# Attention and ternary feed-forward block on Trainium2: weight codes in 2-byte words, GpSimd takes the normalization

### What does this kernel compute?

```python
def reference(x, w_in, b_in, w_out, b_out, w_gate, w_up, w_down):   # x: (8, 2048, 1024)
    xn = layernorm(x)
    return x + attn(xn) + ffn(xn)

# attn: 16 heads of 64, ALiBi bias, causal
    q, k, v = split(xn @ w_in + b_in)
    out = softmax(q @ k.T / 8 + alibi_bias) @ v
    return out @ w_out + b_out

# ffn, INNER = 4096: act_quant rounds each token to 127 levels of its absolute maximum,
# weight_quant rounds a whole matrix to {-1, 0, 1} times its mean absolute value
    def bitlinear(x, w): return act_quant(x) @ weight_quant(w).T
    return bitlinear(silu(bitlinear(x, w_gate)) * bitlinear(x, w_up), w_down)
```

### What does the change do?

Weight codes, fp8, are transposed and stored as 2-byte words in place of 4-byte words, four chunks of weights to one store; an activation tile is quantized with one contiguous instruction in place of two strided ones. The input of the down product has six buffers, where it had two. GpSimd does the product of the softmax normalization, and it subtracts the rounding constant in the layernorm loop. In attention VectorE takes a step's mask after the scores of the next step in the list. The sums of absolute values write over their input.

```diff
@@ attn_order
                     if key in PLAN[(head(s, loc), qh)]:
                         order.append(("score", s, qh, loc) + key)
+                        scored.append(("mask", s, qh, loc) + key)
...
+                while scored and scored[0][4:] != key or scored and scored[0][1:3] != (s, qh):
+                    order.append(scored.pop(0))
                 if si >= 3:
                     pv(s, qh, keys[si - 3])
+            order += scored
+            scored = []
...
             if i < 15:
-                first = max(now, norm[-1][0] - 12.0 if norm else 0.0)
-                norm += [(first + 10.0, ("nrec", i)), (first + 10.0, ("nbc", i)),
-                         (first + 22.0, ("nmul", i, 0)), (first + 23.0, ("nmul", i, 1))]
+                first = max(now, norm[-1][0] if norm else 0.0)
+                norm.append((first + 8.0, ("nrec", i)))
@@ memory
-        self.nq = b(PB + 128, 1024)
+        self.nq = [b(PB + 128 + 1024 * i, 1024) for i in range(2)]
-        self.n2T = [b(OU + 4096 * i, 4096) for i in range(2)]
+        self.n2T = [b(OU + 4096 * i, 4096) for i in range(2)] + [b(X + 4096 * i, 4096) for i in range(4)]
@@ sync, for each tile s of the down product
-                e.wait_ge(self.d["d_n2s0"], 16 * (s + 1))
-                e.wait_ge(self.d["d_n2s1"], 16 * (s + 1))
-                if s >= 2:
-                    e.wait_ge(self.pe["pe_down"], 2 * (s - 1))
...
+                if s < 6:
+                    self.sp_n2T(e, s)
...
+                if s == 5:
+                    for ahead in (6, 7, 8):
+                        self.sp_n2T(e, ahead)
+                elif s > 5 and s + 3 < NT:
+                    self.sp_n2T(e, s + 3)
@@ sp_codes
-        for done in range(self.stored, upto):
-            w, c = divmod(done, 32)
-            e.wait_ge(self.dve["dve_code"], done + 1)
-            e.dma_start(out=self.wdst[w][c],
-                        in_=self.wqm[done % 4].bitcast(I32)).then_inc(self.d["d_code%d" % (done % 4)], 16)
+        for g in range(self.stored // 4, upto // 4):
+            w, c = divmod(g, 8)
+            e.wait_ge(self.dve["dve_code"], 4 * g + 4)
+            e.dma_start(out=self.wdst[w][c], in_=self.wqm[g % 2]).then_inc(self.d["d_code%d" % (g % 2)], 16)
@@ act_abs
-        e.activation(out=self.junk, in_=self.wqb[n % NB], func=AF.Abs,
+        e.activation(out=self.wqb[n % NB], in_=self.wqb[n % NB], func=AF.Abs,
@@ vector, layernorm loop, i >= 2, t = i - 2
-                e.wait_ge(self.act["act_y"], t + 1)
-                if t >= 1:
-                    e.wait_ge(self.dve["dve_nb"], t)
-                for h in range(2):
-                    own.inc(e.tensor_scalar(out=self.nq.rearrange("t (c h p l) -> t h c p l", c=2, h=2, l=2)[:, h],
-                                            in0=self.xt[t % 4].rearrange("t (c p h l) -> t h c p l", c=2, h=2, l=2)[:, h],
-                                            scalar1=MAGIC, scalar2=None, op0=ALU.subtract))
-                own.settled(e)
+                e.wait_ge(self.gp["gp_nq"], t + 1)
                 if t >= 2:
                     e.wait_ge(self.d["d_n%d" % (t % 2)], 16 * (t // 2))
-                e.transpose(out=self.nb[t % 2].bitcast(I32), in_=self.nq.bitcast(I32)).then_inc(self.dve["dve_nb"], 1)
+                e.transpose(out=self.nb[t % 2].bitcast(I32), in_=self.nq[t % 2].bitcast(I32)).then_inc(self.dve["dve_nb"], 1)
@@ vector, attention
-            if ev[0] == "score":
+            if ev[0] == "mask":
                 self.dve_mask(e, ev[1:])
...
-            elif ev[0] == "nmul":
-                self.dve_nmul(e, ev[1], ev[2])
@@ dve_quant
-            for h in range(2):
-                own.inc(e.tensor_scalar(out=self.nq2.rearrange("t (c h p l) -> t h c p l", c=4, h=2, l=2)[:, h],
-                                        in0=hs[:, 2048 * hf:2048 * hf + 2048].rearrange("t (c p h l) -> t h c p l", c=4, h=2, l=2)[:, h],
-                                        scalar1=MAGIC, scalar2=None, op0=ALU.subtract))
+            own.inc(e.tensor_scalar(out=self.nq2, in0=hs[:, 2048 * hf:2048 * hf + 2048], scalar1=MAGIC, scalar2=None,
+                                    op0=ALU.subtract))
@@ dve_code
-        if done >= 4:
-            e.wait_ge(self.d["d_code%d" % (done % 4)], 16 * (done // 4))
-        e.transpose(out=self.wqm[done % 4].bitcast(I32), in_=self.cq.bitcast(I32)).then_inc(self.dve["dve_code"], 1)
+        g, m = divmod(done, 4)
+        if g >= 2:
+            e.wait_ge(self.d["d_code%d" % (g % 2)], 16 * (g // 2))
+        e.transpose(out=self.wqm[g % 2].rearrange("p (j m k) -> p m j k", m=4, k=32)[:, m],
+                    in_=self.cq.rearrange("p (j k) -> p j k", k=32)).then_inc(self.dve["dve_code"], 1)
@@ gpsimd, layernorm loop
-        for i in range(NT):
+        for i in range(NT + 2):
             if i < NT:
                 e.wait_ge(self.act["act_xn"], i + 1)
                 if i >= 2:
                     e.wait_ge(self.pe["pe_xT"], i - 1)
                 e.tensor_copy(out=self.xb[i % 2], in_=self.xn[i % 2]).then_inc(self.gp["gp_xb"], 1)
+            if i >= 2:
+                t = i - 2
+                e.wait_ge(self.act["act_y"], t + 1)
+                if t >= 2:
+                    e.wait_ge(self.dve["dve_nb"], t - 1)
+                e.tensor_scalar(out=self.nq[t % 2], in0=self.xt[t % 4], scalar1=MAGIC, scalar2=None,
+                                op0=ALU.subtract).then_inc(self.gp["gp_nq"], 1)
@@ gpsimd, attention
             elif ev[0] == "nrec":
-                self.gp_nrec(e, ev[1])
-            elif ev[0] == "nbc":
-                self.gp_nbc(e, ev[1])
...
+                self.gp_norm(e, ev[1])
+    def gp_norm(self, e, i):
+
+        self.gp_nrec(e, i)
+        self.gp_nbc(e, i)
+        c0 = 1024 * (i % 2)
+        e.wait_ge(self.d["d_rbc"], 32 * (i + 1))
+        for loc in range(2):
+            e.tensor_tensor(out=self.afm[SEQ[i // 2]][64 * loc:64 * loc + 64, c0:c0 + 1024], in0=self.o_un[loc][0:64, c0:c0 + 1024],
+                            in1=self.rbc[loc], op=ALU.mult).then_inc(self.gp["gp_norm"], 1)
```

More of the change, by code:

```diff
@@ L130, in attn_order @@
              for s in range(8) for qh in range(2)}
-    projs, now = 0, 0.0
+    projs, now, scored = 0, 0.0, []
     def proj(s):
@@ L244, in make_consts, with n2T_at @@
     return eb, m01, np.eye(128).astype(BFNP)
+def n2T_at(s):
+    return s % 2 if s < 6 else (s - 4) % 6
 class Sig:
@@ L281, in __init__ @@
         self.s_acc = d("s_acc", [L, D], F32).ap()
-        self.s_mg = d("s_mg", [INNER, D // 4], I32).ap()
-        self.s_mu = d("s_mu", [INNER, D // 4], I32).ap()
-        self.s_md = d("s_md", [INNER, D // 4], I32).ap()
+        self.s_mg = d("s_mg", [INNER // 4, D * 2], BF16).ap()
+        self.s_mu = d("s_mu", [INNER // 4, D * 2], BF16).ap()
+        self.s_md = d("s_md", [INNER // 4, D * 2], BF16).ap()
         self.s_n2 = d("s_n2", [L, INNER // 2], I32).ap()
@@ L290, in __init__ @@
         self.c_id = nc.inline_tensor(id_np, name="c_id")
-        self.wsrc = [self.w_gate.rearrange("(t p) f -> t p f", p=128),
-                     self.w_up.rearrange("(t p) f -> t p f", p=128),
-                     self.w_down.rearrange("(t p) (s f) -> s t p f", p=128, s=4)]
+        self.wsrc = [self.w_gate.rearrange("(t b m k) f -> t m b k f", b=4, m=4, k=32),
+                     self.w_up.rearrange("(t b m k) f -> t m b k f", b=4, m=4, k=32),
+                     self.w_down.rearrange("(t b m k) (s f) -> s t m b k f", b=4, m=4, k=32, s=4)]
         self.wdst = [w.rearrange("(t p) f -> t p f", p=128) for w in (self.s_mg, self.s_mu, self.s_md)]
@@ L332, in memory @@
         self.ones_row = b(o + 384, 128, 1)
-        self.bv_row = b(o + 512, 1024, 1)
-        self.bo_row = b(o + 1536, 1024, 1)
-        A = (o + 2560 + 15) // 16 * 16
+        self.bo_row = b(o + 512, 1024, 1)
+        A = (o + 1536 + 15) // 16 * 16
         X = A + 16384
@@ L347, in memory @@
         self.wqb = [f(WB + 2048 * i, 1024) for i in range(NB)]
-        self.wqm = [b(WS + 512 * i, 512) for i in range(4)]
-        self.junk = b(WS + 2048, 1024)
-        self.cq = b(WS + 3072, 512)
+        self.wqm = [b(WS + 2048 * i, 2048) for i in range(2)]
+        self.cq = b(WS + 4096, 512)
+        self.bv_row = b(WS, 1024, 1)
         self.wv = b(A, 8192)
@@ L391, in signals @@
         self.d = sems("d_const d_bqk d_bias d_wv d_wo d_wqk0 d_wqk1 d_x0 d_x1 d_x2 d_x3 d_id d_n0 d_n1 "
[L392 to L393 removed]
+                      "d_w0 d_w1 d_w2 d_w3 d_w4 d_w5 d_code0 d_code1 d_sums0 d_sums1 d_rec d_rbc d_mgT d_muT d_mdT "
+                      "d_acc0 d_acc1 d_acc2 d_acc3 d_nT0 d_nT1 d_nT2 d_nT3 d_n2s0 d_n2s1 d_n2T0 d_n2T1 d_n2T2 d_n2T3 d_n2T4 d_n2T5 "
                       "d_res0 d_res1 d_y0 d_y1")
@@ L396, in signals @@
         self.act = sems("act_sqrt act_xT act_xn act_y act_vout act_exp act_abs act_out act_silu")
-        self.dve = sems("dve_own dve_var dve_rstd dve_amax dve_qs dve_nb dve_qk dve_mask dve_evac dve_recip dve_norm "
```

(66 more changed lines are left out.)

9 lines of the change are left out of this document (3 added, 6 removed).

### Where does the old version spend its time?

The page is one execution under the profiler, slowest core; times in us unless marked ns, Lnnn a source line. Parts: engine busy times, 40 slices in busy tenths (PEclk is TensorE's granted clock), DMA queues, the critical chain, the costliest instruction groups (busy, mean ns, idle before and its releaser), DMA issues.

```text
span 1380.4 us, 19536 instructions; the slowest of 8 cores (1361.2 to 1380.4 us)
## 1 busy us (share of the span) xinstructions
PE 1210.6 (88%) x5265; PEld 485.4 (35%) x5304; DVE 793.8 (58%) x1423; ACT 529.6 (38%) x957; POOL 120.5 (9%) x171
## 2 busy tenths in 40 slices
PE   2879787777878887799999999999998999999996
PEld 1333232222322222233444344444443444344342
DVE  6884443675676888321266588888874534511121
ACT  3665798658676666611455211122110011000000
POOL 3211010121111011000000000000000000000000
PEclk9999898989988987799999999999999999999998
DMA  9467895867786678979666437476449134487783
GB/s 184 118 171 159 214 231 148 230 174 200 222 210 216 187 198 187 137 158 207 250 190 188 141 119 174 133 178 120 133 96 196 45 91 107 107 183 170 168 196 77
DMA packets 349001, 228.22 MB, mean 165 GB/s; under 512 B 290144, under 2 KB 304864, under 8 KB 348896
## 3 DMA queue, kind: packets, MB, share of 16 engines
q1 hardware_dynamic: 315696, 176.35, 52.1%
q0 software_dynamic: 30896, 42.23, 13.7%
q10 hardware_dynamic: 2304, 8.39, 1.8%
HBM read 184.72 MB, written 50.46 MB: 170 GB/s over the span
## 4 chain that ended last, share of the span: by engine, by line
PE 62%; DVE 13%; DMA 9%; issue 8%; ACT 5%; SPq 2%; DVEq 1%; POOL 0%; ACTq 0%; POOLq 0%
PE pb L605 30%; PE pb L623 15%; PE pb L681 5%; DMA ar<-s_rec 4%; PE pb L584 4%; ACT ar L805 3%; PE pb L713 3%; PE pb L697 3%; DMA s_rec<-ar 2%; DVE ar L1030 2%; DVE ar L1032 1%; DMA ar<-s_n 1%; PE pb L552 1%; SPq L483 1%; DVE ar L912 1%
## 5 line engine op out<-in xcount | busy, mean ns | idle before, releaser
L605 PE MATMUL pb<-ar 128*128 128x512 fp8e4 x2048 | 462.9, 387 | 0.9 <-DVE ar L876 0.9
L805 ACT ACTIVATE ar<-pb,ar 128x512 bf16<-128x512 f32 (+3 forms) x522 | 264.5, 606 | 128.7 <-PE pb L697 127.9
L605 PEld LDWEIGHTS pb<-ar 128*128 128x128 bf16 x2048 | 196.4, 96 | 265.9 <-issue 1.6
L623 PE MATMUL pb<-ar 128*128 128x512 fp8e4 x1024 | 233.5, 388 | 12.5 <-DMA ar<-s_n 9.6
L780 ACT ACTIVATE ar<-pb,ar 128x512 f32<-128x512 f32 x128 | 88.0, 688 | 377.4 <-PE pb L605 375.5
L681 PE MATMUL pb<-ar 128*128 128x512 bf16 x487 | 140.0, 415 | 45.0 <-DVE ar L1057 20.1
L954 DVE SCALAR_TENSOR_TENSOR ar<-pb,ar 128x512 f32<-128x512 f32 x128 | 94.2, 741 | 129.9 <-PE pb L605 129.2
L713 PE MATMUL pb<-ar 128*65 128x512 bf16 (+3 forms) x502 | 145.1, 374 | 26.0 <-DVE ar L1048 19.1
L623 PEld LDWEIGHTS pb<-ar 128*128 128x128 bf16 x1024 | 98.3, 96 | 147.2 <-issue 17.8
L697 PE MATMUL pb<-ar 64*128 64x512 bf16 (+3 forms) x502 | 118.4, 371 | 21.4 <-ACT ar L805 16.7
L792 ACT ACTIVATE ar<-ar 128x1024 bf16<-128x1024 f32 x96 | 103.2, 1075 | 1.9 <-DMA ar<-w_down 1.9
(11 more groups left out here) (85 smaller groups left out, 765.8 us busy)
## 6 DMA issues: line engine op xcount, KB each, us to landing
ar<-w_gate SPq DMA_DIRECT2D x64, 512.0 KB, 5.4
ar<-w_up SPq DMA_DIRECT2D x64, 512.0 KB, 5.2
ar<-w_down SPq DMA_DIRECT2D x64, 512.0 KB, 5.9
ar<-x SPq DMA_DIRECT2D x32, 512.0 KB, 5.1
s_n<-ar POOLq DMA_DIRECT2D x32, 512.0 KB, 6.0
ar<-s_n SPq DMA_DIRECT2D x64, 256.0 KB, 7.5
ar<-s_rec POOLq DMA_DIRECT2D x32, 256.0 KB, 6.9
s_acc<-ar ACTq DMA_DIRECT2D x16, 512.0 KB, 7.6
```

The costliest lines, as they stand in the source:

```text
L605: ins = e.matmul(self.P[g % 6][:], nT[t % 4][:, c // 4, c % 4 // 2, c % 2], codes[:, c // 4, c % 4, 512 * oc:512 * oc + 512], start=(c == ...
L623: ins = e.matmul(self.P[6 + half][:], n2T[s % 2][:, c // 4, c % 4 // 2, c % 2], md[:, c // 4, c % 4, 512 * half:512 * half + 512], start=( ...
L805: ins = e.activation(out=self.p_sb[loc][at["ring"]][:, q0 - 512 * j:q1 - 512 * j], in_=self.P[at["bank"]][0:128, q0 - st["wlo"]:q1 - st["w ...
```

### How fast was the old version?

| what | before |
|---|---|
| time, median of 3 runs (lowest to highest) | 1390.15 us (1382.96 to 1392.01) |
| the profiled execution: its time, the span in the page | 1381.99 us, 1380.4 us |
| busy over the span: TensorE, VectorE, ScalarE, GpSimd | 1210.6, 793.8, 529.6, 120.5 us |
| gate and up products, down product (TensorE busy) | 462.9 us, 233.5 us |
| TensorE busy in 500 to 600 us (attention), in 680 to 900 us (gate and up) | 78.64 of 100 us, 217.77 of 220 us |
| granted clock in the same two stretches, as a share of full speed | 0.81, 1.00 |
| VectorE: 32 products of the softmax normalization | 38.9 us, 1216 ns each |
| VectorE: 96 transposes of weight codes, 128x256 int32 | 42.7 us, 445 ns each |
| GpSimd: 16 casts, 128x1024 f32 to bf16 | 16.7 us, 1041 ns each |

### Faster or slower?

Run time went up by 32.5%.

The kernel after the change takes 1838.15 us (median of four runs, 1835.35 to 1838.6), the kernel before 1391.08 us in the same comparison: 1.325 times the time, 95% interval 1.321 to 1.330. It is slower by 447 us. In some executions of any of these kernels the cores of one die show a lower granted clock and the time is some per cent longer; the medians count them, the ratios and their intervals leave them out.

The account below looks back on a forecast made before the run. The prediction took TensorE to bound the feed-forward, and TensorE to wait for VectorE in the two stages before. 1390 + 46 (layernorm) - 62 (attention) - 8 (feed-forward) = 1366, rounded up to 1372 us; range 1335 to 1418.

Parts of the forecast that it names:

- Layernorm loses 46 us: Layernorm loop: VectorE's transpose waits for GpSimd's cast and subtraction, 4.6 us a tile over 11 tiles, less 4 us in the tail.
- the 11 tiles: Layernorm loop: the tiles not held by their loads, each expected to lose 4.6 us, 50 us together.
- Attention gains 62 us: Attention: half of TensorE's about 100 us of waits goes, some more through the clock, against slower 2-byte transposes of codes.
- half of TensorE's 100 us of waits would go: Attention: TensorE's waits, such as for evacuations (20.1 us on one line) and masks (19.1 us), were expected to halve.
- the clock would rise: Attention: granted clock, 0.81 to 0.93 there and 1.00 where TensorE is kept busy, adds to the gain.
- Feed-forward gains 8 us at most: Feed-forward: more buffers end some of the down product's 9.6 us wait for input, and stores get larger.

### Why was the prediction wrong?

**Main cause, a term that was missing.** The prediction said 1372 us, with a loss only in the layernorm loop; it had no term for the loads of the weight chunks, and so put at nothing what cost most. The change turned the source of each 512 KB load into a pattern with an outermost dimension of 4: four pieces of 32 rows in place of 128 rows in sequence, in lines that the diff above leaves out. Such a load keeps 4 of the 16 DMA engines busy: four packets were under way at a time, the loads held 25.0% of the engines' time at about 103 GB/s, an issue on SyncE's queue stood 4.8 us instead of 0.4, and ScalarE waited 366.2 us for loads instead of 1.9. The source changed alone in the kernel before raised 1378 us to 1769 us; the same rows read with 32 outermost brought the changed kernel from 1838 us to 1498 us; with 8 outermost the rate doubled to about 209 GB/s and the time was 1565 us. In all these kernels with a changed pattern the weights' rows reach other partitions than the reference wants, with the same bytes and instructions; a kernel with the rows in place and quick loads was not run.

The Trainium skill, page DMA: Bandwidth & Descriptors, section Why a DMA increments its semaphore by 16 and not by 1, states the rule: the outermost dimensions of both patterns set how many engines a copy uses, the largest number up to 16 that divides both. By that rule 4 and 8 outermost give 4 and 8 engines, and 32 gives 16; the shares of 25% and four to five tenths agree, and so do the four, eight and up to sixteen packets under way. The Trainium skill, page DMA: Bandwidth & Descriptors, section Specifications, gives about 27 GiB/s an engine, which is 29 GB/s; the 26 GB/s measured here are a tenth less.

Of the 447 us the loads are worth 340 us, measured on the changed kernel, to 391 us, measured on the kernel before; the layernorm loop, below, makes up most of the rest. How 4.8 us a load became so much can be read from the stages. Before, each pass of attention's list was paced by the engines, and a load landed in some 5 us while others were under way. After the change 119 of the loads were issued in attention's 756.6 us, one every 6.4 us, with the stores of codes in the same queue. ScalarE and VectorE do the sums and codes of the chunks inside the same fixed lists as exponentials and masks, so a late chunk stops both; TensorE's waits for exponentials rose from 16.7 to 173.6 us, and the granted clock in attention fell from 0.87 to 0.70 of full speed, a mean between its levels of 2.4 and 1.2 GHz, in a stage where TensorE idled more; the same products kept it busy 441 us instead of 349. In the feed-forward the chunks of the down weights came late too: 793.9 us against 722.8, while every kernel with quicker loads (8 or 32 outermost) took 704 to 709 us.

**Layernorm loses 46 us: right in mechanism, too small.** It was said that VectorE's transpose would stand behind GpSimd's cast and subtraction, at 1.04 us for the subtraction and 4.6 us a tile. The stage grew by 80 us (136.6 to 216.7), 13.0 us a tile against 6.7. The order was as said; the subtraction takes 2.76 us on GpSimd, not the time of a cast, which adds 1.7 us a tile, 19 us over the 11 tiles that the prediction counted. The wait also came at 15 of the 16 tiles, 102.4 us in all; four more waits of 6.3 to 7.3 us cover, by estimate, the other 15 us that the prediction fell short. With quick loads (32 outermost, here and below) and the subtraction back on VectorE the stage took 138.8 us. The Trainium skill, page GPSIMD Engine Reference, section Engine selection, calls one-input work on GpSimd roughly line-rate; here the cast (1.04 us for 1024 elements a partition) agrees, the subtraction from f32 to bf16 over as many elements (2.76 us, against 0.69 us on VectorE) does not.

**Attention gains 62 us: wrong even with the loads repaired.** It was said that half of TensorE's 100 us of waits would go once VectorE no longer stood for the softmax sums, and that the clock would rise. With quick loads and the subtraction on VectorE attention took 485.7 us, 34 us more than before the change, and the granted clock in it was 0.84, against 0.87. The wait moved: VectorE stood 64.2 us at the reciprocal, since GpSimd gathers the sums in order behind its own products (2.4 us each, against 1.2 us on VectorE) and its waits for memory. With the normalization back on VectorE, in its old places in the list, attention took 460.3 us and the kernel 24 us less; whether the products or the places count is open. Of the 9 us that remain against the old 451.2, slower transposes of the codes are one candidate; that was not tested. A chunk's codes are 512 two-byte words a partition and took 711 ns, where they were 256 four-byte words and took 445 ns. The time goes with the number of words: 512 four-byte words took 712 ns in the layernorm loop.

The late masks were no cause that shows: with the masks right behind their scores again, on the kernel with quick loads and the subtraction on VectorE, the time was 1.0185 of the kernel before (1.0136 to 1.0234), against 1.0143 (1.0119 to 1.0168) with late masks.

**Feed-forward gains 8 us at most: too small, for another reason.** With quick loads it gained 13 to 18 us. The six buffers cannot have done it: TensorE's waits for the input of the down product fell in the direction predicted, from 9.6 to 5.2 us, but its waits for VectorE there rose from 2.7 to 11.7 us, and all waits of the down product from 12.5 to 16.9 us. The products themselves ran faster, as the last section tells.

With quick loads, and both the subtraction and the normalization back on VectorE, what is left of the change is a small gain, 0.995 of the time before (0.9915 to 0.9983): 17 us in the feed-forward and 3 us in layernorm, less 9 us in attention.

### What carries over to other kernels?

When a diff touches the pattern of a bulk load, compare the outermost dimension on both sides first; the same 4 KB rows moved at about 103 GB/s with 4 outermost and at about 209 GB/s with 8, and the sign in a profile is a flat busy share at a simple fraction of 16 and an issue that stands for the length of a transfer. Work given to another engine also inherits that engine's order: here both moves to GpSimd took work from VectorE and gave it back as a wait, once behind a cast that came last (80 us), once behind GpSimd's own products (24 us, with the places in the list). Work out the new loop, with who waits for whom in one round, before counting the busy time as saved.

### What did the hardware show unexpectedly?

Products with fp8 weights that lie 2 bytes apart ran faster than those with weights 4 bytes apart, though both are 128x512 with bf16 on the other side. The chain of work at the end of the down product, first of the kernel before, then of the changed kernel with 32 outermost (start us, us, count):

```profile
1310.09 28.96 PE pb L623 x128
1339.20 28.98 PE pb L623 x128
```

```profile
1442.68 41.61 PE pb L646 x192
```

That is 226 ns a product (28.96 / 128) against 217 ns (41.61 / 192). The kernel before with the new source of chunks, which keeps 4-byte words, also shows 28.98 us for 128. No run changes the distance alone. Over 3072 products the 9.5 ns make 29 us, of which the stage kept 13 to 18.

A DMA that uses few engines also holds up its issuer, once loads come faster than they are moved: SyncE stood 4.8 us in the median issue of a gate or up load, the length of the transfer, where the shortest took 0.53 us. A store of codes in the same queue, though it reads 128 partitions, stood too: one of 512 KB of gate codes had a median issue of 5.3 us, and 0.32 and 0.33 us with 8 and 32 outermost in the loads.
